# Patch loads of a vision-tower kernel: four places of the DMA queue against two pairs

### What is the reference?

```python
h = einsum('bnk,ek->bne', patches(x), W) + b            # 441 x 768 -> 441 x 256
z = layernorm(h)
adj = 32 nearest neighbours of every row of z
q, k, v = split(z @ Wqkv)                                # 8 heads of 64
attn = softmax(where(adj, q @ k.T * SCALE, -inf))
h = h + (attn @ v) @ Wout + bout
z2 = layernorm(h)
sw = softmax((z2 @ W_x + b_x) @ W_slice + b_slice) / temp)   # 64 slices a head
token = (z2 @ W_fx + b_fx) summed with sw, normalised
token = attention among the 64 slice tokens
h = h + (sw @ token) @ W_out + b_out
```

### Which lines change?

The order in which SyncE issues is changed in the stretch of steps 1 to 8 of the attention of image B. Tiles 0 and 1 of the next patches are both issued right after the store of image Z. Tiles 2 and 3 are both issued after step 8 of the probabilities. Waits, sizes, buffers and the other engines' orders stay as they are.

```diff
                     turn_probs(B, 1)
                     turn_probs(B, 2)
+                    turn_probs(B, 3)
+                    turn_probs(B, 4)
+                if Z is not None:
+                    store(Z)
                 if G is not None:
                     load(G, 0)
-                if B is not None:
-                    turn_probs(B, 3)
-                    turn_probs(B, 4)
-                if Z is not None:
-                    store(Z)
-                if G is not None:
                     load(G, 1)
                 if B is not None:
                     turn_probs(B, 5)
                     turn_probs(B, 6)
+                    turn_probs(B, 7)
+                if A is not None:
+                    turn_z2(A)
+                if B is not None:
+                    turn_probs(B, 8)
                 if G is not None:
                     load(G, 2)
-                if B is not None:
-                    turn_probs(B, 7)
-                if A is not None:
-                    turn_z2(A)
-                if B is not None:
-                    turn_probs(B, 8)
-                if G is not None:
                     load(G, 3)
```

More of the change, by code:

```diff
@@ L511, in body @@
                     turn_probs(B, 2)
-                if G is not None:
-                    load(G, 0)
-                if B is not None:
                     turn_probs(B, 3)
@@ L519, in body @@
                 if G is not None:
+                    load(G, 0)
                     load(G, 1)
@@ L523, in body @@
                     turn_probs(B, 6)
-                if G is not None:
-                    load(G, 2)
-                if B is not None:
                     turn_probs(B, 7)
@@ L532, in body @@
                 if G is not None:
+                    load(G, 2)
                     load(G, 3)
```

### Where does the old version spend its time?

How to read it: one execution, slowest core, us unless ns; L and a number is a source line. 1 busy time by engine, 2 the same in 40 slices (tenths; PEclk the granted TensorE clock), 3 DMA queues, 4 the chain that set the end, 5 groups by cost and what they waited for, 6 DMA issues and landing times. The chain is left out here.

```text
span 2744.4 us, 63811 instructions
## 1 busy us (share of the span) xinstructions
PE 2566.5 (94%) x19106; PEld 1559.5 (57%) x19106; DVE 2354.4 (86%) x6801; ACT 1915.2 (70%) x4325; POOL 2172.9 (79%) x2596
## 2 busy tenths in 40 slices
PE   3789999999999999999999999999999999999965
PEld 2345566656555665655566565566656556665533
DVE  3789999998999999899999989999999999998742
ACT  1477777777777777777777777777777777777642
POOL 1488888888888888888888888888888888888741
PEclk8899999999999999999999999999999999999986
DMA  3487877888787888788778877878887787887741
GB/s 117 85 148 142 142 140 143 152 145 138 142 143 142 140 152 145 138 144 141 142 140 152 146 138 142 142 140 143 152 145 139 138 144 141 144 151 125 117 82 28
DMA packets 1345816, 372.58 MB, mean 136 GB/s; under 512 B 1255200, under 2 KB 1344064, under 8 KB 1345472
## 3 DMA queue, kind: packets, MB, share of 16 engines
q1 hardware_dynamic: 1345472, 368.49, 75.2%
HBM read 56.07 MB, written 14.45 MB: 26 GB/s over the span
## 5 line engine op out<-in xcount | busy, mean ns | idle before, releaser
L1681 POOL TENSOR_TENSOR probs<-en,probs 128x441 f16<-128x441 f32 x896 | 914.4, 1043 | 124.0 <-ACT probs L976 119.5
L965 ACT ACTIVATE sm<-sm,nmx 128x441 f32<-128x441 f32 x896 | 583.9, 655 | 236.0 <-DVE nmx L1289 235.9
L1675 POOL TENSOR_SCALAR en<-sm,rec 128x441 f32<-128x441 f32 x896 | 584.1, 665 | 167.1 <-DVE rec L1296 167.1
L1289 DVE CUSTOM_DVE_ANT_0 sm<-scores,mask 128x441 f32<-128x441 f32 x896 | 515.9, 613 | 79.4 <-PE scores L603 29.2
L976 ACT ACTIVATE probs<-sm,rec 128x441 f16<-128x441 f32 x896 | 545.6, 656 | 53.3 <-DMA probsT<-probs 26.9
L646 PE MATMUL front<-wtok_s,patches 128*128 128x256 f32 x1536 | 367.8, 390 | 11.6 <-DVE bias_rows L1210 9.9
L646 PEld LDWEIGHTS front<-wtok_s,patches 128*128 128x128 f32 x1536 | 283.3, 191 | 86.1 <-issue 38.9
L1379 DVE MATCH_REPLACE8 score<-top,score 128x441 f32<-128x441 f32 x512 | 305.0, 605 | 0.0
L1377 DVE MAX8 top<-score 128x8 f32<-128x441 f32 x512 | 288.9, 607 | 1.2
L636 PE MATMUL rest<-probsT,v_h 128*64 128x441 f16 x2048 | 240.0, 355 | 13.9 <-DVE fx_l L1210 10.9
L571 PE MATMUL front<-zT,wqkv_h 128*128 128x441 f16 x512 | 181.0, 353 | 6.9 <-DVE q_l L1210 3.7
(11 more groups left out here) (238 smaller groups left out, 7095.9 us busy)
## 6 DMA issues: line engine op xcount, KB each, us to landing
patches<-xt SPq DMA_DIRECT2D x96, 384.0 KB, 4.3
probsT<-probs SPq DMA_TRANSPOSE x1024, 3.3
patches<-xt SPq DMA_DIRECT2D x64, 192.0 KB, 3.4
out<-res SPq DMA_DIRECT2D x32, 384.0 KB
swT<-sw_hl SPq DMA_TRANSPOSE x128, 3.2
out<-res SPq DMA_DIRECT2D x32, 57.0 KB
probsT<-wqkv SPq DMA_DIRECT2D x1, 1024.0 KB, 6.2
probsT<-wout SPq DMA_DIRECT2D x2, 512.0 KB, 7.9
```

Of the source, the lines that this page charges most:

```text
L965: A_(sm[n][:, 0:TOKENS], sm[n][:, 0:TOKENS], ACT.Exp, scale=-1.0, bias=nmx[:, n:n + 1], accum_out=den[:, n:n + 1]).then_inc(exp_done, 1)
L1289: V.tensor_tensor_reduce(out=sm[n][:, 0:TOKENS], in0=score_banks[n][:, 0:TOKENS], in1=mask[B.turn()][:, t, 0:TOKENS], scale=-SCALE, scalar ...
L1675: G_.tensor_scalar(en[j][:, 0:TOKENS], sm[n][:, 0:TOKENS], rec[:, n:n + 1], 1.0, ALU.mult, ALU.mult)\
L1681: G_.tensor_tensor(probs[n][:, 1, 0:TOKENS], en[j][:, 0:TOKENS], probs[n][:, 0, 0:TOKENS], ALU.subtract)\
```

### How long did it take before?

| what | value |
|---|---|
| time, median of 3 runs | 2747.25 us (2744.67 to 2747.64) |
| profiled execution: time, span | 2746.26 us, 2744.4 us |
| PE busy | 2566.5 us (94%) |
| DVE busy | 2354.4 us (86%) |
| POOL busy | 2172.9 us (79%) |
| ACT busy | 1915.2 us (70%) |
| granted TensorE clock, mean | 0.979 |
| hardware DMA queue, packets' time | 75.2% of 16 engines |
| SyncE's queue waiting for the patch product on PE, whole span | 168.2 us, 35 times |
| PE waiting for a patch load, whole span | 1.6 us, 2 times |
| patch loads issued from 1455 to 1590 us: issue to landing, min/median/max | 3.2/4.0/5.5 us |
| same tile load (t = 0) in successive turns | issued at 1462.32 and 1542.39 us |

### Faster or slower?

The kernel needs nearly the same time, 0.21% more.

The changed kernel takes 2751.99 us (median of 11 runs, 2749.03 to 2754.26) against 2746.19 us before (11 runs, 2744.67 to 2750.32). The ratio is 1.0021 with a 95% interval of 1.0012 to 1.0030: slower by 5.8 us, which is clear of the noise. The interval lies on both sides of 1.002, so whether the loss is above 0.2% is not settled. The profiled execution has a span of 2749.8 us (before: 2744.4).

What follows compares the result with a forecast made beforehand. TensorE was taken to bound the 80 us turn; the new tile 2 wait, less what is given back, left 0 to 0.8 us a turn, likeliest 0.1, 3 us over 32 turns: 2750 us, range 2741 to 2770 us.

Steps and rivals of the forecast that it cites:

- within 0.2%: Outcome class of the forecast: run time within 0.2% of the kernel before; chance 0.50.
- slower by over 0.2%: Outcome class of the forecast: run time more than 0.2% longer than the kernel before; chance 0.37.
- The first pair is harmless.: Tiles 0 and 1 issued together: tile 0 lands by 1478.4 us, 5 us before TensorE starts on it.
- Taking load 2 away ends a wait in the queue, but brings nothing sooner on the path.: SyncE's wait for tile 0's product (168.2 us over the span) ends; transposes behind still need GpSimd's input, so no gain.
- A new wait of 0.6 to 1.8 us a turn at tile 2.: Load 2, issued after step 8, lands at 1501.1 to 1502.3 us; TensorE wants it at 1500.53.
- Much of it is given back.: TensorE's later waits for VectorE and GpSimd, 0.50 and 0.53 us, shrink; 0 to 0.8 us a turn remain.
- The transposes of z2 and step 7 land earlier: With load 2 out of the way, short waits around these transposes go: 0.3 us a turn, ending at 2738 us.

### Why was the prediction right, and where its sum was not?

The forecast was 2750 us, 3 us more than the 2747.25 us known before, with a range of 2741 to 2770 us; measured were 2751.99 us, 5.8 us more than before. The time and the direction held. The ratio is 1.0021 (1.0012 to 1.0030), so between "within 0.2%", which had the highest chance, and "slower by over 0.2%" the runs do not decide. The mechanism held too: a new wait at tile 2, mostly given back. But the time comes in large part from another place than the forecast said, and that the 3 us came so near is in part luck.

**The main cause.** The largest piece of the loss falls in a single turn, the first with attention, where tile 0 and tile 2 both arrive late. With the new order in that turn alone the kernel is about 3.0 us slower (ratio 1.0011, 1.0002 to 1.0020); with the new order in every turn but that one it is about 1.4 us slower (ratio 1.0005, 0.9996 to 1.0014), and no difference is shown. In four profiled executions with the old order in that turn the next turn starts at 202.40 to 203.15 us, in the two with the new order at 206.44 and 207.19 us. The load of tile 0 goes out 8.2 us later than before in that turn (130.26 against 122.11 us), that of tile 2 10.1 us later (149.52 against 139.40 us). There is no older image to project or to store, so TensorE comes to tile 0 about 3.8 us after its load is issued, where a full turn leaves 9.3 us (issued at 1480.13, used at 1489.39 us). It waits 2.59 us for tile 0, works through it in 4.39 us instead of 2.86 at a lower clock, and waits 1.00 us for tile 2.

**"The first pair is harmless."** Right for a full turn: tiles 0 and 1 together in every turn gave 1.0002 (0.9993 to 1.0011) and no wait for patches in any full turn. Not so in the first attention turn: there they made a wait of 2.45 us, which did not show in the time as long as tile 2 kept its place, but did together with a late tile 2. The weak step is the multiplication of one full turn by 32: the turns in which the pipeline fills have another order of arrival and were not looked at.

**"Taking load 2 away ends a wait in the queue, but brings nothing sooner on the path."** Right. The wait of SyncE, which issues all loads, for the patch product fell from 168.2 to 50.6 us over the span, its wait for GpSimd's probabilities rose from 316.2 to 356.1 us, and no turn became shorter by it.

**"A new wait of 0.6 to 1.8 us a turn at tile 2."** Right in kind, too large in size: 0.49 us in the turn that was read, and over 28 turns 6.3 us in 11 of them, 0.23 us a turn. The prediction set the landing of 4.3 to 5.5 us against the 3.7 us that one turn left between the new issue of tile 2 and its use. Over 29 turns of the kernel before, the distance from the old issue of tile 3, whose place tile 2 takes, to the use of tile 2 is 2.55 to 4.39 us, median 3.95; after the change, load 2 has a median of 4.31 us to its use, waits included, and lands after 3.9 to 4.5 us in all but two turns. It arrives just as it is wanted. In the one turn in which it took 5.7 us, TensorE waited 1.90 us, and that turn is the second place where time is lost (1.61 us).

**"Much of it is given back."** Right, but by one of the two waits that were named, not by both. Before the change TensorE waited 23.4 us in these turns for VectorE's fx_l, at two places of a turn, and 14.0 us for GpSimd's sw_hl. The waits for fx_l fell by 6.5 us against 6.3 us of new waits. The wait for sw_hl stayed at 14 us, also with tile 2 delayed by a further two issues. What can be given back is therefore 0.87 us a turn (23.4 us over 27 turns), where the prediction had 1.03 us from both. Beyond it the delay counts in full, and the lower clock behind a long wait adds to it: with tile 3 issued ahead of tile 2 the wait was 2.2 us a turn and the kernel took 2801.57 us; one transpose step later still, 3.1 us a turn and 2860.54 us.

**"The transposes of z2 and step 7 land earlier": the way to the other side.** Nothing of it is in the traces: TensorE had no wait for z2 in full turns before the change (and 0.2 us, once, after it), so there was nothing to win there.

What stays open is the exact split. The timed intervals are 2.5 us wide to either side, and tiles 2 and 3 paired in every turn, with tiles 0 and 1 at their old places, cost 4.1 us (1.6 to 6.6), while that kernel was only 0.7 to 1.5 us late behind the first attention turn; 1.83 us of the rest fell in one full turn, in which tile 2 took 5.9 us to land. Why it landed late there was not found.

### What carries over to other kernels?

A load that is moved later in a shared queue has to be checked in the shortest turn as well as in the full one: while a pipeline fills, the work that hid the load is not there yet. In the full turn, count the distance from issue to use over all turns and not in one, and take as slack only those later waits whose releaser does not itself follow from the delayed work: the waits for fx_l shrank with the delay, the wait for sw_hl did not. In the trace GpSimd wrote that sw_hl behind its work on the new image's own rows, for which it waited 0.4 us a turn before the change and 1.0 us with tile 2 issued behind tile 3, so it came later together with TensorE. Here the new order stands near a cliff: two more issues ahead of the load cost 2%.

### What did the runs show of the hardware?

The bytes of one queue wait their turn. Tile 3 landed a median of 3.3 us after its issue when it went ahead of tile 2; behind tile 2 it took 4.3 us. This agrees with the Trainium skill, page "DMA: Bandwidth & Descriptors", section "Queues, rings and completion order", which says that each DMA engine takes the descriptors of one issuer in the order of their ring. How long a load takes also hangs on what stands around it: in the changed kernel tile 0 took 6.3 us in the first attention turn and 4.6 to 6.0 us in the full turns, in the kernel before 4.0 us and 3.7 to 4.6 us. The number of transposes before it is not the reason, for six stood right before it at both places in the first attention turn; the reason was not looked for.

A wait of TensorE can cost nearly twice its length. After a wait of 3.20 us the granted clock was 0.50, the 1.2 GHz level, and twelve products took 5.49 us instead of 2.86; after waits of 1.4 to 1.9 us they mostly took 2.86 us, and with tile 3 ahead of tile 2 two waits of 2.10 us were followed by 2.86 us in one turn and by 4.54 us in another. Even the kernel before had such a stretch where the pipeline fills (0.62 from 132.0 to 136.5 us), and a kernel with the same order in that turn had none (1.00 from 132.0 to 136.6 us). Tile 0 of that turn started at 136.45 us in the one and at 133.80 us in the other. The Trainium skill, page "TensorE: Matmul & The Clock Gate", section "What's actually happening", names the same two levels and says that the moment of the step varies from run to run; the traces agree with both.
